# An opening with four of eight tiles turned by VectorE, and the router brought in by four shifted transfers

## The diff under test

The router is loaded four times, 256 KB each, into four 32-row bands that are shifted against each other by 32 columns, with zeros at the sides. Two VectorE turns (35 blocks of 32 columns each) make one `rT4` that serves both forms of the product: all four bands at one block index give the turned chunk that `make_first_zp` reads, and a band's own index gives what the row-group form reads. Tiles 0 to 3 are still turned by TensorE. Tiles 4 to 7 are turned by VectorE in two instructions, and their product is made in row groups (`make_next_zp`, 4 x 2 matmuls of 128 columns in each of 16 steps), split around the first logits and the second set of matrices. `rT_sb`, `make_rT4` and the copies of both are gone. The sum of the router's rows comes from five additions on GpSimd and a product with ones. The order of the small loads, of the PSUM homes and of the instructions up to group 2 changes too.

```diff
+RB = HB + NQ - 1
...
-        rT4 = sb("rT4", [P, HB, NE])
+        rT4 = sb("rT4", [P, RB, NE])
...
-        router_sb = out_sb[0:NE, 1, :]
-        router_rows = xT_sb[0:NE, 1].rearrange("e c t r -> e (c t r)").rearrange("e (b q r) -> e b q r", b=HB, q=NQ)
-        rT_sb = out_sb[:, 2, 0:HC * NE].rearrange("p (c e) -> p c e", c=HC)
+
+        router4 = xT_sb[:, 1].rearrange("p c t r -> p (c t r)")[:, 0:NE // Q * RB * Q].rearrange("p (s h) -> p s h", s=NE // Q)
+
+        r_parts = sT_sb[0:Q].rearrange("p t n -> p (t n)")[:, 0:HB // 2 * NE].rearrange("p (b e) -> p b e", e=NE)
...
-        first_xT = [x_sb[:, SLOTS - GT + HG * b:SLOTS - GT + HG * (b + 1), :].rearrange("p t h -> p (t h)")
-                    .rearrange("p (c t n) -> p c t n", c=HC, t=HG) for b in range(2)]
+        first_xT = x_sb[:, SLOTS - GT:SLOTS - HG, :].rearrange("p t h -> p (t h)").rearrange("p (c t n) -> p c t n", c=HC, t=HG)
+        next_xT = x_sb[:, SLOTS - HG:SLOTS, :].rearrange("p t h -> p (t h)").rearrange("p (b t r) -> p b t r", b=HB, t=HG)
...
-        terms_ps = p_ps[:, 3 * BANK + P * PAIR:3 * BANK + P * PAIR + 3 * NE].rearrange("p (f e) -> p f e", f=3)
-        first_zp_ps = [p_ps[:, 3 * BANK + P * PAIR * b:3 * BANK + P * PAIR * (b + 1)] for b in range(2)]
-        first_z_ps = [out_ps[1][:, P * PAIR * b:P * PAIR * (b + 1)] for b in range(2)]
-        first_logit_ps = [out_ps[1][:, BANK + NE * HG * b:BANK + NE * HG * (b + 1)] for b in range(2)]
+        attT_ps = out_ps[0][:, 0:B]
+        terms_ps = p_ps[:, 0:3 * NE].rearrange("p (f e) -> p f e", f=3)
+        first_zp_ps = p_ps[:, 3 * BANK:3 * BANK + P * PAIR]
+        first_z_ps, next_z_ps = out_ps[1][:, 0:P * PAIR], out_ps[1][:, 0:P * HG]
+        first_logit_ps = [out_ps[1][:, BANK:BANK + NE * HG], p_ps[:, 0:NE * HG]]
...
+        FIRST_HOME = [even, odd, even, odd, even, odd, p_high, even]
+
         def out_bank(j):
-            return TAIL_HOME[j - TAIL] if j >= TAIL else (even, odd)[j % 2]
+            return TAIL_HOME[j - TAIL] if j >= TAIL else FIRST_HOME[j] if j < GT else (even, odd)[j % 2]
...
+        def load_router(engine, q):
+            engine.dma_start(router4[Q * q:Q * q + Q, :, Q * (NQ - 1 - q):Q * (NQ - 1 - q) + H],
+                             router.rearrange("(s e) h -> e s h", e=Q)).then_inc(router_loaded, 16)
...
-            sp.dma_start(w0_sb, w0).then_inc(net_loaded[0], 16)
-            sp.dma_start(router_sb, router).then_inc(router_loaded, 16)
+            for q in range(NQ // 2):
+                load_router(sp, q)
...
-            pool.wait_ge(router_loaded, 16)
-            pool.tensor_copy(router_rows, router_sb.rearrange("e (b r) -> e b r", r=Q).unsqueeze(2).to_broadcast([NE, HB, NQ, Q])).then_inc(rows_set, 1)
+            pool.wait_ge(consts_set, 3)
+
+            pool.wait_ge(rT4_ready, 2)
+            pool.tensor_tensor(r_parts, rT4[0:Q, NQ - 1:NQ - 1 + HB // 2, :], rT4[0:Q, NQ - 1 + HB // 2:RB, :], ALU.add).then_inc(r_total_ready, 1)
+            for k in range(1, R_STEPS):
+                n = HB >> (k + 1)
+                pool.wait_ge(r_total_ready, k)
+                pool.tensor_tensor(r_parts[:, 0:n], r_parts[:, 0:n], r_parts[:, n:2 * n], ALU.add).then_inc(r_total_ready, 1)
...
+            def keep_next_zp():
+                act.wait_ge(zp_done, 2)
+                act.wait_ge(z_done, 1)
+                nc.scalar.activation(zp_sb[:, 0:HG].rearrange("p t (q r) -> p q t r", q=NQ),
+                                     p_ps[:].rearrange("p (q n) -> p q n", q=NQ)[:, :, 0:Q * HG].rearrange("p q (t r) -> p q t r", t=HG),
+                                     ACT.Copy).then_inc(zp_kept, 1)
...
-            act.dma_start(w2_sb[:], w2).then_inc(net_loaded[2], 16)
             act.dma_start(b0_row, b0.unsqueeze(0)).then_inc(net_loaded[0], 16)
+            act.dma_start(w0_sb, w0).then_inc(net_loaded[0], 16)
+            for q in range(NQ // 2, NQ):
+                load_router(act, q)
             act.dma_start(w1_sb, w1).then_inc(net_loaded[1], 16)
             act.dma_start(b1_row, b1.unsqueeze(0)).then_inc(net_loaded[1], 16)
-            act.dma_start(b2_row, b2.unsqueeze(0)).then_inc(net_loaded[2], 16)
             act.wait_ge(consts_set, 3)
             nc.scalar.activation(act_warm[:], ones[:, 0:1], ACT.Gelu)
+            act.dma_start(w2_sb[:], w2).then_inc(net_loaded[2], 16)
+            act.dma_start(b2_row, b2.unsqueeze(0)).then_inc(net_loaded[2], 16)
             act.dma_start(rb_row, router_bias.unsqueeze(0)).then_inc(rb_loaded, 16)
...
-            act.wait_ge(rT_done, 1)
-            nc.scalar.activation(rT_sb, rT_ps.rearrange("p (c e) -> p c e", c=HC), ACT.Copy).then_inc(rT_kept, 1)
...
-            for j in range(3):
+            for j in range(HG):
                 keep_first(j)
             for h in range(HH):
                 keep_mats(slice(0, GT), 0, h, early_done, early_kept)
-            nc.scalar.activation(row_terms[:].rearrange("p (f e) -> p f e", e=NE), terms_ps, ACT.Copy).then_inc(small_kept, 1)
-            keep_first(3)
-            keep_first(4)
             for h in range(HH):
                 keep_mats(slice(GT, EARLY), 0, h, early_done, early_kept)
-            keep_first_zp(0)
-            keep_first(5)
-            keep_first_z(0)
-            keep_first(6)
+            keep_first_zp()
+            act.wait_ge(terms_done, 1)
+            nc.scalar.activation(row_terms[:].rearrange("p (f e) -> p f e", e=NE), terms_ps, ACT.Copy).then_inc(small_kept, 1)
+            keep_first_z()
             exponentials(0)
-            keep_first(7)
             for h in range(HH):
                 keep_mats(slice(EARLY, NJ), EARLY, h, late_done, late_kept)
-            keep_first_zp(1)
+            keep_next_zp()
             keep_first_sT(0)
-            keep_first_z(1)
-            keep_rT4(0)
-            keep_rT4(1)
+            keep_next_z()
...
+            def turn_router(part):
+                nc.vector.transpose(rT4[:, :, Q * part:Q * part + Q], router4[:, part].rearrange("p (b r) -> p b r", r=Q)).then_inc(rT4_ready, 1)
+
+            def turn_next(pair):
+                j = HG + 2 * pair
+                for k in (j, j + 1):
+                    dve.wait_ge(x_loaded[k], 16)
+                nc.vector.transpose(next_xT[:, :, 2 * pair:2 * pair + 2, :].rearrange("p c t r -> p t c r"),
+                                    x_sb[:, j:j + 2, :].rearrange("p t (c r) -> p t c r", r=Q)).then_inc(next_ready, 1)
...
-            dve.wait_ge(router_loaded, 16)
-            nc.vector.tensor_reduce(r_total[:], router_sb, AX.X, ALU.add).then_inc(r_total_ready, 1)
+            dve.wait_ge(sides_set, 2 * NQ - 2)
+            dve.wait_ge(router_loaded, 16 * NQ)
+            turn_router(0)
...
+            turn_router(1)
...
-            for j in range(1, GT - 1):
+            for j in range(1, HG):
                 keep_first(j)
+            for pair in range(HG // 2):
+                turn_next(pair)
...
             turn_pair(1, 0, 1)
+            turn_pair(1, 0, 2)
             begin(1)
-            turn_pair(1, 0, 2)
             turn_pair(1, 0, 3)
-            dve.wait_ge(rT4_done, 2)
             turn(1, 1)
             softmax(1)
             turn(2, 0)
             turn(2, 1)
-            for g in range(1, NG):
+            begin(2)
+            softmax(2)
+            turn(3, 0)
+            begin(3)
+            turn(3, 1)
+            softmax(3)
+            turn(4, 0)
+            turn(4, 1)
...
-            def make_rT4(half):
-                for b in range(HB // 2 * half, HB // 2 * (half + 1)):
-                    last = nc.tensor.transpose(p_ps[:, NE * b:NE * b + NE], router_rows[:, b].rearrange("e q r -> e (q r)"), ident[0:NE, 0:NE])
-                last.then_inc(rT4_done, 1)
...
-                    pe.wait_ge(first_kept[half], HG * (b + 1))
+                    pe.wait_ge(first_kept[half], HG)
                 for c in range(HC):
                     for s in range(2):
-                        last = nc.tensor.matmul(first_zp_ps[b][NE * s:NE * s + NE, :], rT_sb[:, c, :],
-                                                first_xT[b][:, c, PAIR * s:PAIR * (s + 1), :].rearrange("p t n -> p (t n)"),
+                        last = nc.tensor.matmul(first_zp_ps[NE * s:NE * s + NE, :], rT4[:, NQ * c + NQ - 1, :],
+                                                first_xT[:, c, PAIR * s:PAIR * (s + 1), :].rearrange("p t n -> p (t n)"),
                                                 start=(c == 0), stop=(c == HC - 1))
                 last.then_inc(zp_done, 1)
 
-            def make_first_z(b):
-                pe.wait_ge(zp_kept, b + 1)
+            def make_next_zp(part):
+                if part.start == 0:
+                    pe.wait_ge(next_ready, HG // 2)
+                    pe.wait_ge(zp_kept, 1)
+                    pe.wait_ge(small_kept, 1)
+                for m in range(HB // 2)[part]:
+                    for q in range(NQ):
+                        for s in range(2):
```

(143 more changed lines are left out.)

7 lines of the change are left out of this document (1 added, 6 removed).

## What the kernel has to compute

```python
h    = gelu(cond @ W0 + b0); h = gelu(h @ W1 + b1)              # 128 samples x 128
att  = softmax(h @ W2 + b2)                                     # 128 x 8
agg  = einsum('bk,koi->boi', att, weight[..., 0])               # a 64 x 64 matrix per sample
flat = (einsum('boi,bih->boh', agg, x) + (att @ bias_k)[:, :, None]).reshape(8192, 1024)
scores = softmax(flat @ router.T + router_bias)                 # 8192 x 64 experts
w, idx = top_k(scores, 8)
out  = x + (flat * w.sum(-1) + w_dense(w, idx) @ expert_bias)   # 8192 x 1024
```

## The kernel as it stood

| what | value |
|---|---|
| time, median of 3 | 231.15 us |
| the profiled execution: own time, span | 233.49 us, 231.6 us |
| mean granted clock of TensorE | 0.995 |
| TensorE busy | 219.3 us (95%) |
| TensorE weight loads busy | 122.5 us (53%) |
| VectorE busy | 147.5 us (64%) |
| ScalarE busy | 119.9 us (52%) |
| GpSimd busy | 34.3 us (15%) |
| chain that ended last | PE 84%, DVE 8%, ACT 2%, DMA 1% |
| L414, VectorE's turns (two tiles, half the columns) | 56, mean 1214 ns |
| bytes moved, mean rate | 68.76 MB, 297 GB/s |

### One profiled run, no edit

One profiled execution on the slowest core, in us unless ns is written; L12 is line 12 of the kernel. 1 busy time (PEld: TensorE's weight loads), 2 busy tenths in 40 slices (PEclk: granted clock), 3 DMA queues, 4 the chain that ended last, 5 costly groups with the idle time before them and its releaser, 6 DMA issues.

```text
span 231.6 us, 8045 instructions
## 1 busy us (share of the span) xinstructions
PE 219.3 (95%) x3514; PEld 122.5 (53%) x3514; DVE 147.5 (64%) x440; ACT 119.9 (52%) x132; POOL 34.3 (15%) x33
## 2 busy tenths in 40 slices
PE   3999999998999999999899999999999989999991
PEld 2897775453765545545544644554554725434330
DVE  2432889995699897589619892689639830770002
ACT  3537675345426523753357433734373427767662
POOL 2502203002402300140002400240012202000000
PEclk9999999999999999999999999999999999999997
DMA  6999999995970998699779999899974404485877
GB/s 166 378 413 323 345 406 404 413 360 204 366 245 3 358 367 319 237 364 376 299 267 328 368 383 334 294 353 369 349 294 184 178 8 183 185 339 207 345 287 277
DMA packets 19811, 68.76 MB, mean 297 GB/s; under 512 B 2430, under 2 KB 2944, under 8 KB 19776
## 3 DMA queue, kind: packets, MB, share of 16 engines
q1 hardware_dynamic: 19480, 68.17, 79.1%
q10 hardware_dynamic: 296, 0.07, 0.1%
HBM read 34.68 MB, written 33.55 MB: 295 GB/s over the span
## 4 chain that ended last, share of the span: by engine, by line
PE 84%; DVE 8%; ACT 2%; issue 2%; DMA 1%; ACTq 1%; DVEq 0%
PE out_ps L666 36%; PE p_ps L560 19%; PE p_ps L666 5%; PE p_ps L606 4%; DVE xT_sb L414 4%; PE p_ps L614 3%; PE p_ps L577 3%; PE p_ps L571 2%; PE p_ps L588 2%; PE out_ps L668 2%; DMA scores<-in_L_cond_b_dram 1%; PE out_ps L672 1%; ACT out_sb L304 1%; PE p_ps L594 1%; DVE out_sb L541 1%
## 5 line engine op out<-in xcount | busy, mean ns | idle before, releaser
L672 PE MATMUL out_ps<-x_sb,aT_own 64*64 64x512 f32 x228 | 106.2, 595 | 0.7 <-issue 0.7
L666 PE MATMUL out_ps<-x_sb,aT_own 64*64 64x512 f32 x228 | 105.9, 594 | 0.7 <-ACT out_sb L304 0.6
L304 ACT ACTIVATE out_sb<-out_ps,out_bias,w_sum 128x1024 f32<-128x1024 f32 (+1 forms) x57 | 65.8, 1194 | 47.4 <-PE out_ps L672 47.3
L668 PE MATMUL out_ps<-experts_sb,sT_sb 64*64 64x512 f32 x192 | 89.4, 598 | 0.0
L670 PE MATMUL out_ps<-experts_sb,sT_sb 64*64 64x512 f32 x192 | 89.4, 598 | 0.0
L414 DVE STREAM_TRANSPOSE xT_sb<-x_sb 128x1024 f32<-128x1024 f32 x56 | 64.8, 1214 | 23.5 <-DMA x_sb<-in_x_dram 23.5
L666 PEld LDWEIGHTS out_ps<-x_sb,aT_own 64*64 64x64 f32 x228 | 27.6, 133 | 54.8 <-issue 41.3
L560 PE MATMUL p_ps<-xT_sb,rT 32*64 32x256 f32 x1792 | 52.7, 377 | 1.8 <-issue 1.3
L560 PEld LDWEIGHTS p_ps<-xT_sb,rT 32*64 32x64 f32 x1792 | 40.2, 131 | 18.4 <-issue 12.6
L672 PEld LDWEIGHTS out_ps<-x_sb,aT_own 64*64 64x64 f32 x228 | 27.7, 132 | 2.1 <-issue 2.1
L251 POOL TENSOR_TENSOR z_halves<-z_halves 128x512 f32<-128x512 f32 x7 | 8.9, 1275 | 109.3 <-ACT z_halves L285 109.3
(11 more groups left out here) (111 smaller groups left out, 285.1 us busy)
## 6 DMA issues: line engine op xcount, KB each, us to landing
x_sb<-in_x_dram SPq DMA_DIRECT2D x64, 512.0 KB, 6.8
out_dram<-out_sb SPq DMA_DIRECT2D x62, 512.0 KB, 3.8
out_dram<-out_sb SPq DMA_DIRECT2D x4, 256.0 KB, 2.8
experts_sb<-n_L_ffn_expert_bias_dram SPq DMA_DIRECT2D x2, 256.0 KB, 13.6
out_sb<-L_ffn_router_weight_dram SPq DMA_DIRECT2D x1, 256.0 KB, 3.8
out_sb<-in_L_cond_weight_dram SPq DMA_DIRECT2D x4, 32.0 KB
out_sb<-in_cond_dram SPq DMA_DIRECT2D x1, 64.0 KB, 2.0
out_sb<-in_L_cond_W_dram SPq DMA_DIRECT2D x1, 64.0 KB
```

Of the source, the lines that this page charges most:

```text
L304: nc.scalar.activation(out_sb[:, j % OT, cols], out_bank(j)[:, cols], ACT.Identity, bias=out_bias[:, j % KEEP:j % KEEP + 1], scale=w_sum[: ...
L666: nc.tensor.matmul(into[low, to_a], aT_own[low, own, :], x_sb[low, s, to_a], start=first, stop=last)
L668: nc.tensor.matmul(into[low, to_b], sT[high, own_high, low], experts_sb[high, to_b], start=first, stop=last)
L672: done = nc.tensor.matmul(into[high, to_b], aT_own[high, own, :], x_sb[high, s, to_b], start=first, stop=last)
```

## On the chip

The edit cost 6.4% of the run time.

The kernel after took 246.32 us, the median of 6 runs (245.3 to 250.21), beside 231.68 us of the kernel before (6 runs). The ratio is 1.0636, with a 95% interval of 1.0607 to 1.0666: it is about 14.6 us slower. The profiled execution took 246.53 us, with a span of 244.7 us.

What follows compares the result with a forecast made beforehand. TensorE, busy 95% of the span, was taken to bound the kernel; 5.8 us less work on it, partly eaten by later loads, turns and copy waits, left some 2.3 us: 228.8 us, range 226.3 to 231.3.

Steps and rivals of the forecast that it cites:

- TensorE bounds the kernel, so less work on it comes off the end: Whole kernel: TensorE busy 95% of the span, so 5.8 us less opening work comes off the end unless new waits eat it.
- its 40 turns: TensorE's opening: the router's eight turns, 1.04 us, and the 32 turns for rT4, twice 1.14 us, go away.
- The product in row groups costs 4.9 us, by the rate of the same form in the making of the matrices: Second product, tiles 4 to 7: 256 instructions of 128 columns, about 4.9 us, priced from 2.5 us for 128.
- The small network is 1 to 1.5 us later: Opening: the network, which already waited for a bias that took 3.29 us to land, comes 1 to 1.5 us later.
- the further bytes alone at full rate: Opening loads: 0.77 MB of further router transfers at 406 GB/s, 1.9 us, in front of w1, b1, w2, b2 and x.
- A router turn ahead of the first copy, about 1 us with the wait of the whole product for four copies: First copy out of PSUM: a VectorE router turn stands before it, and the product awaits four copies, another 1 us.
- VectorE's 3.4 us of further work falls where it was idle: VectorE gains about 3.4 us of work, mostly before 26 us, where it was idle.
- The prediction's strongest way to the slow side: VectorE full between 34 and 38 us; later loads and extra turns delay first outputs and group 2's product: 232.5 us.

Runs made afterwards that it cites:

- the router's part alone: Kernel before with four router transfers, VectorE's router turns, GpSimd sum and one rT4, tiles 4 to 7 still turned by TensorE: 237.14 us; transfers cut to a quarter: 233.63 us.
- the kernel with the router's part alone and the small loads first: Kernel before with only the router's change, w1, b1, w2, b2 ahead of its third and fourth transfer, router turns behind the network's steps: 239.4 us.
- the kernel with the pause: Kernel after with the loads of x from tile 12 on held until the first group's second product is done: 245.96 us, ratio 1.0609.

## Afterwards

### Why the prediction was wrong

The prediction was 228.8 us, 2.3 us faster; the kernel became 14.6 us slower (246.32 against 231.68 us).

**The main cause is the new product of tiles 4 to 7.** It puts 256 very short matmuls and their weight loads, 512 instructions, close together in TensorE's program. TensorE's instructions come in blocks of 256, and in this stretch the fetch of the next block started only 3.2 to 3.7 us after the one before was entered. Under full data traffic the first instruction of the next block started 5.7 us after that entry, while this stretch used a block up in 2.2 us at the full clock. So TensorE stood still for 3.55 and 2.89 us before the first output, and for 2.19 us in group 2. From within the first hole (33.5 us) until 47.1 us its granted clock was 0.50 (1.2 GHz). With tiles 4 to 7 put back on TensorE and the rest of the router's change kept, the kernel took 237.14 us, without those holes and at the full clock: this part, with the new orders that came with it, costs 4.0% of the time, about 9 us. With data transfers held off during the stretch, the fetches started after 0.4 and 1.1 us instead of 3.2 and 3.7 us, the holes shrank to 0.85 and 2.18 us, the clock stayed full through them, and the first output came 4.2 us earlier.

**The second cause is the router's 0.77 MB of further transfers** in front of the small network's weights and x. With each transfer cut to a quarter, the kernel after took 244.04 us and the router's part alone 233.63 us: 1.4% less in both, about 3.4 us, each uncertain by some 0.7 points. The last 0.8%, 1.9 us, is what the router's part costs even so. It was not taken apart; both router turns in front of the first copy out of PSUM are a candidate.

Point by point:

- *TensorE bounds the kernel, so less work on it comes off the end.* This step failed. With the router's part alone TensorE's busy time fell by 3.4 us (219.3 to 215.9 us), as its 40 turns had been priced (3.3 us), and the kernel became 2.3% slower all the same. In the whole change the busy time did not even fall (219.3 to 219.8 us): at half the clock matmuls last twice as long, those of the first outputs 0.83 instead of 0.42 us a step. TensorE is bound by its instructions' arrival too, and a busy share of 95% does not show how near that limit is.
- *The product in row groups costs 4.9 us, by the rate of the same form in the making of the matrices.* As a rate this was right: 45 matmuls took 0.98 us, which makes 5.6 us for 256. It was taken from a burst of 64 matmuls, which fits within a block. Over 256 it does not hold: with two holes and the lower clock, the product stretched from 27.1 to 41.2 us: 6.6 us of its own, 5.8 us of holes, and 1.8 us of other work put between its parts. This is the step that made the sum wrong, and no term stood for it.
- *The small network is 1 to 1.5 us later.* The mechanism was right and the size was not: the wait for b1, the bias of its second layer, grew from 3.29 to 8.18 us, and TensorE's first tile came at 13.75 instead of 8.95 us, 4.8 us later. The prediction counted the further bytes alone at full rate, 1.9 us. The bytes are not all: with them cut to a quarter b1 still landed only at 8.8 us. Its place in the queue is a large part: issued ahead of the router's third and fourth transfer it was there for its matmul at 6.4 us, but the router then came late (12.5 us). What the x tiles on the other queue add to b1's wait was not separated.
- *A router turn ahead of the first copy, about 1 us with the wait of the whole product for four copies.* Right as a place: the turn stands in the chain of waits, 1.34 us at 15.40 us.
- *VectorE's 3.4 us of further work falls where it was idle.* Its busy time rose by 3.7 us (147.5 to 151.2 us), and none of the large waits of TensorE ended with VectorE. The prediction's strongest way to the slow side, VectorE full at 34 to 38 us, was the wrong danger: VectorE was busy for 3.96 us of those 4 us and TensorE did not wait for it. Its 232.5 us was far too small.

The loss can be followed by TensorE's stations. The first output is 8.4 us late (43.1 against 34.7 us). The product of group 1 is 10.9 us late (49.2 against 38.3 us), since the output matmuls before it began at half the clock. That of group 2 is 9.5 us late, that of group 3 13.5 us late, after the hole at 75.9 us and 87 matmuls at 52 ns each instead of 29 (4.54 us / 87, 3.71 us / 128), at a granted clock of 0.50 from 77.9 to 81.3 us. At the end it is 13.1 us. Whether the hole in group 2 comes from the new order there or from where the block's end now falls was not separated; it stood at the same instruction in all four kernels that had the new product of tiles 4 to 7 (1.87 to 2.29 us). Neither is needed for such a hole: in the kernel with the router's part alone and the small loads first, which keeps the old product and order, one of 2.27 us stood in the product of group 3, at a block's end too.

### What to carry to other kernels

A rate of short matmuls taken from a burst of 64 does not hold for 256 in a row: count the instructions per microsecond, and compare the time in which TensorE runs 256 of them with the time from one instruction block to the next in the trace (here 5 to 7 us from entering a block to the first moment at which the next could run, while data moved at about 400 GB/s; an estimate from the landings and the 1.4 us that the holes lasted after them). Where "issue" stands before a matmul for over a microsecond, look whether a transfer of the instruction queue landed 1 to 2 us before it ended. Work that saves TensorE time by splitting into many small instructions belongs where long matmuls stand between them, and bytes added at the very start are paid by whatever small load is queued last.

### What the runs showed of the hardware that was not expected

- A fetch of 16,384 bytes took 0.9 to 2.0 us itself, but mostly started 1.5 to 4.5 us after the block before was entered where much data moved. With a nearly idle DMA between 30 and 38 us it was 0.4 and 1.1 us. In the traces of all eight kernels no fetch started more than 1.1 us ahead of the first instruction of the block before, so TensorE never seemed to hold more than the block it ran and the next.
- In these eight traces 21 holes of over 1.2 us stand at a block's end. Each ended 1.2 to 1.6 us after a block had landed.
- The kernel before has two of them, 1.31 us at 110 us and 1.30 us at 186 us.
- Within a hole of 3.55 us, begun at 30.8 us, the granted clock fell to 0.50 and stayed there for 13.7 us (33.5 to 47.1 us), though TensorE was busy for much of that time. In the kernel with the pause, holes of 0.85 and 2.18 us were not followed by a fall, and a wait of 4.5 us for x was (0.50 from 46.4 to 53.2 us). The Trainium skill, page "TensorE: Matmul & The Clock Gate", section "What's actually happening", has the same two levels, 1.2 and 2.4 GHz, and an idle engine falling to the lower one; the trace agrees on both.
- Holding the loads of x back for some 10 us gave TensorE 4.2 us by the first output and cost 7.21 us of waiting for x afterwards.
